# First layer: pair sums on GpSimd for all eight value products, scores before the router, value projection beside the key projection

## The diff under test

All eight value products get their halves added on GpSimd before `out_step`. TensorE does the last score group ahead of the router. Keys and values of the next tile are projected together, by four 64 x 64 matmuls on the halves of the block-diagonal weights, values into the bank that `out_step` will write first; ScalarE keeps that v in a new buffer `v_next` (halves swapped) and copies it into `v_pad` later, and `r_free`, for which the first `out_step` waits, now waits for v as well. q of the next tile is projected before the fourth `out_step`. GpSimd does three of its four score windows, then the reciprocal root, then the fourth. VectorE does `up_in` after the expert numbers instead of before.

```diff
@@
 AV_SLOTS = (1, 0), (1, 1), (2, 0), (2, 1), (0, 0), (0, 1), (1, 0), (1, 1)
 GW = 4
 SLOT = GW * T
-PAIRED = 6
+WINDOWS_FIRST = 3
 A_LINKS = 3
 R_LINKS = 4
 LATE_EXPERTS = 4
@@
         topi = w1(8).bitcast(U32)
         topf = w1(2)
         zr = [w1l(SLOT) for _ in range(3)]
+        v_next = work[:, used[1]:used[1] + T]
         w2 = lambda n: carve(work, 2, n)
@@
             def add_pairs():
-                for n in range(PAIRED):
+                for n in range(STEPS):
                     z = half_slot(n)
                     pool.wait_ge(s.av_read, n + 1)
                     pool.tensor_tensor(z[:, 0:SLOT // 4], z[:, 0:SLOT // 4], z[:, SLOT // 4:SLOT // 2],
@@
                 pool.tensor_tensor(counts[:, bass.ds(i + 1, 1), :], counts[:, bass.ds(i + 1, 1), :],
                                    onehot[:, bass.ds(i, 1), 1, :], ALU.add).then_inc(s.counted, 1)
-            def multiply_windows(i):
+            def multiply_windows(i, lo, hi):
                 z = zr[POOL_SLOT]
-                pool.wait_ge(s.q_copied, i + 1)
-                pool.wait_ge(s.k_copied, i + 1)
-                if later(i):
-                    pool.wait_ge(s.w_done, STEPS * i - 4)
-                for n in range(GW):
+                if lo == 0:
+                    pool.wait_ge(s.q_copied, i + 1)
+                    pool.wait_ge(s.k_copied, i + 1)
+                    if later(i):
+                        pool.wait_ge(s.w_done, STEPS * i - 4)
+                for n in range(lo, hi):
                     at = POOL_GROUP * GW + n
                     pool.tensor_tensor(z[:, n * T:(n + 1) * T], q, k_pad[:, at:at + T], ALU.mult).then_inc(s.pool_qk_done, 1)
             def turn(i, before2=True, before=True, after=True):
-                multiply_windows(i)
+                multiply_windows(i, 0, WINDOWS_FIRST)
                 if before:
                     root()
+                multiply_windows(i, WINDOWS_FIRST, GW)
                 if before2:
                     pool.wait_ge(s.b_normed, i)
                     add_ffn(i - 2)
@@
                     sc.wait_ge(s.d_done, 4 * i)
                 sc.activation(k_pad[:, LEFT:LEFT + T], ps[:, RBANK + 1, :], ACT.Identity, bias=bias_att[:, 1:2]).then_inc(s.k_copied, 1)
+            def keep_v(i):
+
+                sc.wait_ge(s.v_projected, i + 1)
+                if later(i):
+                    sc.wait_ge(s.v_copied, i)
+                for h in range(2):
+                    rows, other = slice(h * C, (h + 1) * C), slice((1 - h) * C, (2 - h) * C)
+                    sc.activation(v_next[other], ps[rows, RBANK, :], ACT.Identity,
+                                  bias=bias_att[rows, 2:3]).then_inc(s.v_kept, 1)
+
             def copy_v(i):
-                sc.wait_ge(s.v_projected, i + 1)
+                sc.wait_ge(s.v_kept, 2 * (i + 1))
                 if later(i):
                     sc.wait_ge(s.w_done, STEPS * i)
-                sc.activation(v_pad[:, LEFT:LEFT + T], ps[:, 3, :], ACT.Identity, bias=bias_att[:, 2:3]).then_inc(s.v_copied, 1)
+                sc.activation(v_pad[:, LEFT:LEFT + T], v_next, ACT.Copy).then_inc(s.v_copied, 1)
             def gate_swapped(i):
@@
                     gate(i - 1)
                 if after:
                     copy_k(i + 1)
+                    keep_v(i + 1)
                     sc.wait_ge(s.k_copied, i + 2)
+                    sc.wait_ge(s.v_kept, 2 * (i + 2))
                     sc.sem_inc(s.r_free, 1)
                     copy_q(i + 1)
             sc.wait_ge(s.iota_done, 4)
             copy_k(0)
+            keep_v(0)
             copy_q(0)
             sc.wait_ge(s.heads_turned, 2)
             for f in range(2):
@@
                 invert_sums(i)
                 normalise_exps(i)
                 if before:
-                    up_in(i - 1)
                     top_experts(i - 1)
                     expert_numbers(i - 1)
                     mark_experts(i - 1)
+                    up_in(i - 1)
                 for n in range(STEPS):
                     av(i, n)
@@
                     pe.wait_ge(s.av_read, STEPS - 2)
                 mm(ps[:, QBANK, :], w_att[:, 0, :], xn[:, :]).then_inc(s.q_projected, 1)
-            def project_k(i):
+            def kv_may_start(i):
+
                 pe.wait_ge(s.ctx_loaded, 16 * (i + 1))
                 if later(i, 2):
+                    pe.wait_ge(s.r_read, i - 1)
                     pe.wait_ge(s.xo2_ready, 2 * (i - 1))
-                mm(ps[:, RBANK + 1, :], w_att[:, 1, :], ctx_t[:, :]).then_inc(s.k_projected, 1)
-
-            def project_v(i):
-                mm(ps[:, 3, :], w_att[:, 2, :], ctx_t[:, :]).then_inc(s.v_projected, 1)
+
+            def project_kv(i):
+
+                lo, hi = slice(0, C), slice(C, P)
+                mm(ps[hi, RBANK, :], w_att[lo, 2, lo], ctx_t[lo, :])
+                mm(ps[lo, RBANK + 1, :], w_att[lo, 1, lo], ctx_t[lo, :])
+                mm(ps[hi, RBANK + 1, :], w_att[hi, 1, hi], ctx_t[hi, :]).then_inc(s.k_projected, 1)
+                mm(ps[lo, RBANK, :], w_att[hi, 2, hi], ctx_t[hi, :]).then_inc(s.v_projected, 1)
             def scores(i, g):
@@
             def out_step(n):
                 par = n % 2
-                if n < PAIRED:
-                    pe.wait_ge(s.pairs_added, n + 1)
-                    if n == PAIRED - 1:
-                        pe.sem_clear(s.pairs_added)
-                else:
-                    pe.wait_ge(s.av_read, n + 1)
-                    if n == STEPS - 1:
-                        pe.sem_clear(s.av_read)
-                last_w = GW // 2 if n < PAIRED else GW
-                for w in range(last_w):
+                pe.wait_ge(s.pairs_added, n + 1)
+                if n == STEPS - 1:
+                    pe.sem_clear(s.pairs_added)
+                    pe.sem_clear(s.av_read)
+                for w in range(GW // 2):
                     for r in range(2):
                         rows = slice(r * C, (r + 1) * C)
                         to = r if w % 2 == 0 else 1 - r
                         ins = mm(ps[to * C:(to + 1) * C, RBANK + w % 2, par * 4 * CT:(par + 1) * 4 * CT],
                                  w_att[rows, 3, rows], half_slot(n)[rows, w * 4 * CT:(w + 1) * 4 * CT],
-                                 n == 0 and w < 2, n == STEPS - 1 and w >= 2)
+                                 n == 0, n == STEPS - 1)
                 ins.then_inc(s.w_done, 1)
             def outputs(i, after):
@@
                 pe.sem_clear(s.p_ready)
                 spread_round(0)
                 if after:
-                    project_k(i + 1)
+                    project_kv(i + 1)
                 for m in range(1, ROUNDS):
                     pe.wait_ge(s.av_read, 2 * m - 1)
                     spread_round(m)
@@
                         if n == 0 and after:
                             pe.wait_ge(s.r_free, 1)
                             pe.sem_clear(s.r_free)
-                        if n == PAIRED - 1 and after:
+                        if n == 3 and after:
                             project_q(i + 1)
                         out_step(n)
@@
             pe.wait_ge(s.small_loaded, 16 * N_FIRST)
             pe.wait_ge(s.ident_done, 2)
             def turn(i, before2=True, before=True, after=True):
-                project_v(i)
                 scores(i, 0)
                 if before2:
                     for f in range(4):
@@
                 scores(i, 2)
                 if before:
                     turn_x2(i - 1)
-                    pe.wait_ge(s.v_copied, i + 1)
-                    route(i - 1)
                 scores(i, 3)
                 if before:
+                    route(i - 1)
                     for f in range(4):
                         gate_up(i - 1, 0, f)
-                    for f in range(4):
+                    for f in range(3):
                         gate_up(i - 1, 1, f)
+                if after:
+                    kv_may_start(i + 1)
+                if before:
+                    gate_up(i - 1, 1, 3)
                 outputs(i, after)
             project_q(0)
-            project_k(0)
+            kv_may_start(0)
+            project_kv(0)
             pe.wait_ge(s.heads_done, 7)
             for f in range(2):
                 pe.transpose(ps[:, 0, f * P:(f + 1) * P], heads[:, f, :, :].rearrange("p g j -> p (g j)"),
```

More of the change, by code:

```diff
@@ L230, in build @@
                 late_loaded
-                heads_done heads_turned spread_ready q_projected k_projected v_projected r_free q_copied k_copied v_copied
+                heads_done heads_turned spread_ready q_projected k_projected v_projected v_kept r_free q_copied k_copied v_copied
                 qk_done pool_qk_done d_done diff_read exp_done p_ready bc_done av_read pairs_added w_done r_read xo2_ready x1_done
@@ L580, in copy_k, with copy_v @@
                 sc.activation(k_pad[:, LEFT:LEFT + T], ps[:, RBANK + 1, :], ACT.Identity, bias=bias_att[:, 1:2]).then_inc(s.k_copied, 1)
-            def copy_v(i):
+            def keep_v(i):
```

(7 more changed lines are left out.)

## What the kernel has to compute

```python
def _L0_xattn_ref(x, cond, Wq, bq, Wk, bk, Wv, bv, Wo, bo):   # 8 heads, window 16, T = 512, C = 64
    q, k, v = _pointwise(Wq, bq, x), _pointwise(Wk, bk, cond), _pointwise(Wv, bv, cond)
    k, v = pad(k), pad(v)                                      # 8 left, 7 right
    k_win, v_win = k[:, :, idx], v[:, :, idx]                  # (B, H, hd, T, W)
    dots = jnp.einsum('bhdt,bhdtw->bhtw', qh, k_win) * scale
    attn = jax.nn.softmax(dots, axis=-1)
    out = jnp.einsum('bhtw,bhdtw->bhdt', attn, v_win)
    return _pointwise(Wo, bo, out.reshape(B, C, T))
...
x = x + tanh(g_xattn[0]) * _L0_xattn_ref(_layernorm(x), ctx_4096, ...)
x = x + tanh(g_ffn[0]) * _L0_ffn_ref(_layernorm(x), ...)       # shared FFN + 16 experts, top 2 by a router
```

## Baseline

| | before |
|---|---|
| median of 3 runs | 923.18 us (921.29 to 923.62) |
| the profiled execution | 925.05 us, its span 923.3 us |
| PE busy | 803.7 us (87%) |
| DVE busy | 727.5 us (79%) |
| POOL busy | 419.9 us (45%) |
| ACT busy | 261.4 us (28%) |
| turn 238 to 270.3 us of the span (32.3 us) | PE 29.48, DVE 28.22, POOL 15.86, ACT 6.50 us busy, granted clock 1.00 |
| the two-window score products of successive turns start at | 239.01 and 271.19 us |

### One profiled run, no edit

One profiled execution on the slowest core, in us unless ns is written; L12 is line 12 of the kernel. 1 busy time (PEld: TensorE's weight loads), 2 busy tenths in 40 slices (PEclk: granted clock), 3 DMA queues, 4 the chain that ended last, 5 costly groups with the idle time before them and its releaser, 6 DMA issues.

```text
span 923.3 us, 19225 instructions
## 1 busy us (share of the span) xinstructions
PE 803.7 (87%) x7137; PEld 514.6 (56%) x7137; DVE 727.5 (79%) x1062; ACT 261.4 (28%) x469; POOL 419.9 (45%) x458
## 2 busy tenths in 40 slices
PE   5679989989998989999898868999999369999886
PEld 1354566466456646655664655777777245555553
DVE  4778988988898898889888764588882368888873
ACT  1111212112121221212122012444444234444551
POOL 4416534643653464365336324466661334455321
PEclk8789999999999999999999998999999679999999
DMA  6011012202101220110000044555553332333210
GB/s 240 1 69 70 18 51 68 68 0 68 68 31 37 68 68 0 68 34 23 11 23 12 2 155 127 159 161 164 166 167 119 120 92 91 92 102 94 88 45 35
DMA packets 32077, 71.01 MB, mean 77 GB/s; under 512 B 6128, under 2 KB 6256, under 8 KB 31792
## 3 DMA queue, kind: packets, MB, share of 16 engines
q1 hardware_dynamic: 25424, 49.88, 15.4%
q0 software_dynamic: 6320, 20.71, 8.0%
q10 hardware_dynamic: 304, 0.01, 0.0%
HBM read 49.88 MB, written 20.71 MB: 76 GB/s over the span
## 4 chain that ended last, share of the span: by engine, by line
PE 58%; DVE 29%; issue 6%; ACT 4%; POOL 1%; DMA 1%; DVEq 1%; POOLq 0%; ACTq 0%
PE ps L1177 53%; DVE w_exp L783 7%; DVE w_exp L813 6%; PE ps L1181 5%; DVE stats L744 3%; DVE X L1081 2%; DVE X L823 1%; DVE X L819 1%; ACT work L574 1%; ACT work L570 1%; ACT w_exp L716 1%; DVE w_exp L1132 1%; DVE w_exp L1142 1%; DMA w_exp<-y_slots,slot_of 1%; DVE w_exp L1138 1%
## 5 line engine op out<-in xcount | busy, mean ns | idle before, releaser
L1177 PE MATMUL ps<-w_exp,work 128*32 128x256 f32 (+1 forms) x1494 | 202.6, 412 | 11.4 <-DVE w_exp L783 10.6
L813 DVE TENSOR_TENSOR w_exp<-ps,work 128x1024 f32<-128x1024 f32 x128 | 150.5, 1217 | 11.5 <-PE ps L1177 5.6
L1177 PEld LDWEIGHTS ps<-w_exp,work 128*32 128x32 f32 (+1 forms) x1494 | 115.0, 138 | 64.8 <-DVE w_exp L783 37.1
L1177 PE MATMUL ps<-work 32*128 32x256 f32 (+1 forms) x1152 | 92.8, 396 | 43.9 <-DVE w_exp L813 24.7
L424 POOL TENSOR_TENSOR w_exp<-w_exp 128x512 f32<-128x512 f32 x96 | 119.9, 1273 | 18.7 <-DVE w_exp L813 18.6
L783 DVE SCALAR_TENSOR_TENSOR w_exp<-ps,bias_att,work 128x1024 f32<-128x1024 f32 (+1 forms) x80 | 116.1, 1486 | 12.9 <-ACT work L574 12.9
L1177 PEld LDWEIGHTS ps<-work,w_shared 128*128 128x128 f32 x1024 | 115.6, 192 | 6.2 <-issue 6.2
L1177 PE MATMUL ps<-work,w_shared 128*128 128x128 f32 x1024 | 118.8, 277 | 0.0
L1177 PE MATMUL ps<-w_exp,w_att 64*64 64x256 f32 (+1 forms) x1312 | 103.3, 395 | 14.8 <-ACT w_exp L716 11.5
L508 POOL DMA_INDIRECT work<-x_rows,work x47 | 79.0, 1680 | 65.3 <-PE ps L1181 58.9
L1177 PEld LDWEIGHTS ps<-work 32*128 32x128 f32 (+1 forms) x1152 | 63.5, 190 | 80.4 <-DVE w_exp L813 53.1
(11 more groups left out here) (149 smaller groups left out, 1071.2 us busy)
## 6 DMA issues: line engine op xcount, KB each, us to landing
y_slots<-work SPq DMA_DIRECT2D x47, 256.0 KB, 2.3
ctx_t<-in_ctx SPq DMA_DIRECT2D x32, 256.0 KB, 2.6
w_exp<-in_w_gu SPq DMA_DIRECT2D x16, 512.0 KB, 3.8
X<-in_x SPq DMA_DIRECT2D x16, 256.0 KB, 3.9
w_exp<-in_w_dn SPq DMA_DIRECT2D x16, 256.0 KB, 4.3
x_rows<-work SPq DMA_DIRECT2D x16, 256.0 KB, 2.0
out<-w_exp SPq DMA_DIRECT2D x16, 256.0 KB, 2.0
w_shared<-in_w_sgu SPq DMA_DIRECT2D x1, 2048.0 KB, 7.8
```

Of the source, the lines that this page charges most:

```text
L813: dve.tensor_tensor(half_slot(n).rearrange("p (w c t) -> p c w t", w=GW, c=4), ps[:, bank:bank + 2, :].rearrange("p b (h w t) -> p (b h) w ...
L1177: return pe.matmul(out, lhsT, rhs, start=start, stop=stop, **kw)
```

## Timing with the edit

About level: a run takes 0.28% more time than it did.

The changed kernel takes 926.64 us (median of 20 runs, 922.27 to 931.11), the one before 923.65 us in its 20 runs (921.23 to 925.6): a ratio of 1.0028, interval 1.0016 to 1.0041. It became 0.28% slower; 914.5 us (906 to 921) was forecast.

A forecast was written before the change was run, and what follows sets the result against it. Layer 0's 16 turns of 32.2 us were taken as bound by a loop alternating between TensorE and VectorE. Terms 0.8 - 0.35 + 0.15 = 0.6 us a turn, 9 us over 15 turns, gave 914.5 us (906 to 921).

The forecast's parts named there:

- the end of the turn "as even": End of turn: GpSimd's 1.25 us adds, then one 0.66 us output step, taken as even with the whole steps replaced.
- the scores ahead of the router: Middle of the turn: TensorE doing scores first brings the first value product 0.8 us sooner.
- the first output step waits for the copies of k and v: First output step waits for key and value copies and stands before the third spread: 0.35 us taken back.
- the earlier query projection: End of turn: the 0.53 us wait for the query copy goes, of which 0.15 us counts.
- The rival on the other side: Projection matmuls don't overlap, first output step 1.5 us later: 0.9 us a turn lost, 936 us; chance of slower 0.08.

## Looking back

### Why the prediction was wrong

The forecast was a gain of 0.6 us in each of layer 0's turns, 9 us in all. The measured time is 926.64 us against 923.65 us, 0.28% slower. The main cause: with all eight value products halved on GpSimd, its adds stand on the path at the end of each turn, and its score windows, which follow them, run into VectorE's add to X. Together this costs 0.96 us a turn, and the rest of the change gains 0.93 us, where my terms for it came to 0.6 us. With GpSimd back at six adds and everything else as changed, the kernel took 911.39 us against 922.32 us before (turn 31.25 us); with the eight adds alone put into the kernel before it took 934.06 us (turn 33.03 us).

**The step that failed: the end of the turn "as even".** I set GpSimd's add of 1.25 us and one output step of 0.66 us behind the last value product, 1.91 us, and took this as even with the whole output steps that they replace, which ended 1.98 us behind it. Measured it was 2.40 us. Two pieces were not in my sum. The eight adds run back to back at 1.27 us each against 1.21 us for a value product, so they fall behind, and the eighth ends 1.46 us behind the last product instead of 1.25. Then 0.28 us pass until the output step begins. The add to X, which waits for that step, comes 4.15 us behind the last product instead of 3.80; with six adds and the new order it comes 3.69 us behind. So the term that I put at nothing costs 0.46 us a turn (4.15 - 3.69).

**The term that was missing: what the later GpSimd windows run into.** My sum had no term for this. The adds end later, so GpSimd's score windows start 1.41 us behind the last value product instead of 0.56 us, and the add to X falls into the midst of one. It took 1.20 us instead of 0.69 in nearly every turn (median 1.194 against 0.693): 0.51 us a turn. With only two windows ahead of it, it took 0.69 us; with ScalarE's copy of v moved away it still took 1.20 us. The Trainium skill has a rule for it ("SBUF — State Buffer", section "Who interferes with whom"): a VectorE instruction with two SBUF inputs and a GpSimd instruction that reads SBUF exclude each other, whichever starts first holding the shared ports for its whole length. The trace agrees: the add ends 0.55 us behind the window that it meets, and in the kernel before, where it came first, the window took 1.73 us instead of 1.1.

**Right: the scores ahead of the router.** I put the first value product 0.8 us sooner. From the end of the add to X it comes 16.89 us later instead of 17.88: 0.99 us, somewhat more, though no run separates the early scores from the rest of the new order. VectorE's idle time ahead of the maximum fell from 1.77 to 0.31 us, and the expert numbers now fill time in which VectorE would wait for the gate and up products.

**Right in kind, too large: the first output step waits for the copies of k and v.** It starts later and holds back the third round of spreading, as said, but the value products grew from 9.82 to 9.97 us only: 0.15 us, where I had taken back 0.35 us.

**Near, and small: the earlier query projection.** I counted 0.15 us for it at the end of the turn. VectorE's wait ahead of the score products fell from 0.53 to 0.28 us (it waits for TensorE now, not for the copy of q), and with six adds the add to X came 3.69 us behind the last product instead of 3.80: 0.11 us.

**The rival on the other side didn't happen.** It was that the four projection matmuls would not overlap. They took 1.09 us together, against 1.12 us for the key projection alone before:

```profile
260.26 1.12 PE L1177 MATMUL ps<-ctx_t,w_att 128*128 128x512 f32 x2
```

The Trainium skill says of small matmuls on separate tiles of the array that they run at the same time ("TensorE: Matmul & The Clock Gate", section "Part 3: Packing small matmuls — row/col tiling"); the trace agrees with its 1.09 us for four. The slower outcome came on another way than the one that I had named as the strongest.

**What stays open.** The turns are equal within 0.03 us, so they don't make the 3 us between the medians. In the profiled executions 1.2 us lie in layer 0, where the first score products start 2.06 us later (the first copy of q now follows the copies of k and v). Behind it the 80 matmuls took 13.93 us instead of 9.46 us, at a granted clock of 0.65 instead of 1.00, most of it spent at the lower of the two levels; what follows took 2.5 us less. The slower time doesn't need that stretch: with ScalarE's copy of v moved later, the same 80 matmuls took 9.46 us and the kernel 926.63 us; and the kernel with six adds had the slow stretch (its 64 gate and up matmuls took 11.24 us against 7.63 us before) and was the fastest of all. Over the whole program the time does go with the clock. Of the changed kernel's 20 executions, the five with a mean granted clock of 0.970 or more took 922.27 to 924.45 us, the nine with 0.966 or less 924.82 to 931.11 us. At the same mean clock, 0.976, two executions of the changed kernel took 922.27 and 922.29 us and two of the kernel before 921.28 and 921.31 us: 1.0 us apart, near the 1.2 us of layer 0. The rest of the 3 us is not explained; which stretches set the clock of the executions without a trace was not measured.

### What to carry to other kernels

Taking work from a busy engine to an idle one pays only for the items that have others behind them; the last ones of a phase lie on the path, and there the chain of add, handover and shorter matmul must be set against the longer matmul, 2.40 us against 1.98 here. When an engine ends later, look at what it does next and which instruction of another engine falls into that: here 0.51 us a turn came from a neighbour's instruction that wasn't touched. A change of several parts with a result near zero may hold a good and a bad part of the same size: undoing one part gave 1.2%.

### What the runs showed of the hardware that I had not expected

- VectorE's add of two SBUF tensors waits for a GpSimd window in progress to end and then takes 0.55 us. In the first such turn of the kernel before it took 1.80 us. It began at 46.26 us, 0.01 us behind the start of the fourth window, which ended at 47.52 us (46.25 + 1.27), and it ended at 48.06 us, 0.54 us behind that window. In a later turn of the same kernel it began 0.09 us ahead of the next window (242.27 against 242.36) and took 0.69 us, while the window took 1.73 us. The order of the two starts goes with which of them waits:

```profile
46.25 1.27 POOL L452 TENSOR_TENSOR w_exp<-work 128x512 f32<-128x512 f32 x1
46.26 1.80 DVE L823 TENSOR_TENSOR X<-X,work 128x512 f32 x1
```

- The normalisation (one SBUF tensor with two columns as scalars) is held in the same way: it took 1.45 us instead of 0.54 with the two late windows. GpSimd's window, a multiply, took 1.73 us when it was the one to wait.
- Moving one more window behind the reciprocal root didn't remove the collision here; the late windows held another instruction, and with two of them late the turn was 0.42 us longer than with one. With six adds, the windows were over before the add to X began, and it took 0.69 us.
